# Issuing the shift rows' transfers from ScalarE in a decoder layer

### Which function is being tuned?

```python
x = _layernorm(x + sliding_window_attention(x, Wq, Wk, Wv, Wo))   # window 128, softmax over 2 blocks
x = _layernorm(x + experts(x, token_ids, ctx, ctx, ctx))          # 4 experts by token id, silu(g) * u
x = _layernorm(x + int8_linear(x, weight, bias))                  # rounded weights and rows
```

### What was edited?

The transfer of each unit's shift row leaves SyncE's program, whose wait for the copy stays. In ScalarE's program the row of unit 0 is issued before the value copies of token tile 6, that of unit 1 ahead of the loop over units, and that of unit u + 2 behind the exponential of unit u. Sizes, buffers and semaphores are the same.

```diff
@@ SyncE
             for u in range(NU):
 
-                _, i, heads, _ = unit(u)
+
                 sp.wait_ge(shift_copied, u + 1)
-                sp.dma_start(qs[SHIFT:SHIFT + 2, i, heads, :], shift_rows[:, u % 4, :]).then_inc(shift_stacked[u % 4], 16)
-
-
                 st, third = divmod(u + 1 - LEAD, US)
@@ ScalarE
             act.wait_ge(v_padded, 4)
+
+            def stack_shift(u):
+
+                _, i, heads, _ = unit(u)
+                act.wait_ge(shift_copied, u + 1)
+                act.dma_start(qs[SHIFT:SHIFT + 2, i, heads, :], shift_rows[:, u % 4, :]).then_inc(shift_stacked[u % 4], 16)
+
             for t in range(NT):
+                if t == 6:
+                    stack_shift(0)
                 act.wait_ge(v_done, t + 1)
...
+            stack_shift(1)
             for u in range(ALL_STEPS):
                 if u < NU:
                     exponentials(u)
+                if u + 2 < NU:
+                    stack_shift(u + 2)
                 if 2 <= u < STEPS and u % DU == 0:
                     copy_out(u // DU - 1)
```

### Where does the old version spend its time?

One profiled execution on the slowest core, in us unless ns is written; L12 is line 12 of the kernel. 1 busy time (PEld: TensorE's weight loads), 2 busy tenths in 40 slices (PEclk: granted clock), 3 DMA queues, 4 the chain that ended last, 5 costly groups with the idle time before them and its releaser, 6 DMA issues.

```text
span 246.4 us, 8951 instructions
## 1 busy us (share of the span) xinstructions
PE 196.0 (80%) x3856; PEld 146.2 (59%) x3856; DVE 154.2 (63%) x416; ACT 81.1 (33%) x106; POOL 42.5 (17%) x54
## 2 busy tenths in 40 slices
PE   8998820887758877679999987997899895998920
PEld 3346510765647666468777765875686763887700
DVE  3576630488728649743396499539956609579974
ACT  2465200452613623522282262229224340001010
POOL 7000000000000001300041032001511505257312
PEclk9999985599967989979999998999999999799975
DMA  6644636242571562510410230000001000100101
GB/s 188 203 138 144 197 122 197 84 122 82 159 228 54 153 191 65 182 45 3 135 64 3 72 130 4 3 3 3 4 3 46 4 0 0 43 0 4 43 0 43
DMA packets 14969, 19.50 MB, mean 79 GB/s; under 512 B 1747, under 2 KB 13139, under 8 KB 13779
## 3 DMA queue, kind: packets, MB, share of 16 engines
q1 hardware_dynamic: 13298, 17.88, 23.8%
q10 hardware_dynamic: 1632, 1.05, 1.4%
HBM read 14.55 MB, written 4.19 MB: 76 GB/s over the span
## 4 chain that ended last, share of the span: by engine, by line
PE 52%; DVE 14%; issue 13%; DMA 9%; SPq 7%; ACT 2%; POOL 1%; POOLq 0%; DVEq 0%; ACTq 0%
PE cb L983 9%; PE cb L994 9%; PE lg L824 7%; SPq L320 6%; PE obank L908 5%; DMA qs<-shift_rows 5%; DMA spread<-parts 4%; PE s_both L841 4%; PE lg L817 2%; PE obank L911 2%; DVE am L291 2%; PE obank L922 2%; PE s_own L824 2%; PE ca L775 1%; PE s_both L817 1%
## 5 line engine op out<-in xcount | busy, mean ns | idle before, releaser
L469 ACT ACTIVATE probs<-lg 128x1536 f32<-128x1536 f32 x32 | 46.4, 1450 | 96.5 <-PE lg L817 96.4
L561 DVE TENSOR_REDUCE negmax<-s_both 128x2 f32<-128x320 f32 x64 | 31.4, 490 | 54.3 <-PE s_both L817 51.6
L824 PE MATMUL lg<-qs,ks 74*32 74x160 bf16 (+4 forms) x1024 | 29.2, 229 | 13.0 <-DMA qs<-shift_rows 11.1
L416 POOL TENSOR_TENSOR rstd<-veps,half 128x2 f32<-128x2 f32 (+1 forms) x14 | 9.8, 700 | 158.1 <-DVE veps L642 158.1
L824 PEld LDWEIGHTS lg<-qs,ks 74*32 74x32 bf16 x1024 | 23.0, 103 | 16.6 <-DMA qs<-shift_rows 11.5
L841 PE MATMUL s_both<-ks,qs 72*32 72x160 bf16 x512 | 24.8, 249 | 4.2 <-DVE shift_rows L587 3.1
L908 PE MATMUL obank<-probs,v_aug 128*32 128x256 f32 x256 | 23.5, 417 | 2.8 <-DVE o_tok L599 1.2
L817 PE MATMUL lg<-tri,identb 128*32 128x128 bf16 x384 | 25.6, 234 | 0.0
L994 PE MATMUL cb<-ctx_sb,am 128*128 128x256 f32 x96 | 24.1, 406 | 1.6 <-DVE am L291 1.6
L561 DVE TENSOR_REDUCE negmax<-s_own 128x4 f32<-128x512 f32 x32 | 21.8, 681 | 4.6 <-PE s_own L817 4.5
L983 PE MATMUL cb<-xm,ctx_sb 128*128 128x256 f32 x96 | 23.9, 405 | 0.0
(11 more groups left out here) (141 smaller groups left out, 320.4 us busy)
## 6 DMA issues: line engine op xcount, KB each, us to landing
qs<-spread SPq DMA_DIRECT2D x24, 192.0 KB
ks<-spread SPq DMA_DIRECT2D x24, 192.0 KB
spread<-parts SPq DMA_DIRECT2D x48, 64.0 KB, 3.7
x_sb<-x SPq DMA_DIRECT2D x4, 256.0 KB, 4.1
ctx_sb<-ctxT SPq DMA_DIRECT2D x4, 256.0 KB, 5.3
y_out<-res SPq DMA_DIRECT2D x3, 256.0 KB, 2.1
xT_sb<-xT SPq DMA_DIRECT2D x2, 256.0 KB, 3.7
xT_sb<-xT SPq DMA_DIRECT2D x1, 512.0 KB, 6.4
```

The lines of the kernel that those rows point to most:

```text
L416: pool.tensor_tensor(rstd[:, k, tiles], veps[:, k, tiles], half[:, tiles], ALU.pow).then_inc(rstd_made, 1)
L469: nc.scalar.activation(probs[:, u % 3, :], lg[:, :, :].rearrange("p a b -> p (a b)"), ACT.Exp, scale=SCALE).then_inc(probs_made, 1)
L561: dve.tensor_reduce(dst, scores, AX.X, ALU.max, negate=True).then_inc(max_taken, 1)
L824: pe.matmul(place[g * Q4:(g + 1) * Q4, cols], stationary[:, g * Q4:(g + 1) * Q4], moving[:, cols], start=first, stop=False, skip_group_che ...
```

### What were the times without the change?

| | |
|---|---|
| median of 3 runs | 249.12 us (247.16 to 250.36) |
| the profiled execution | 248.68 us, span 246.4 us |
| TensorE matmul busy | 196.0 us (80%) |
| VectorE busy | 154.2 us (63%) |
| ScalarE busy | 81.1 us (33%) |
| waits of TensorE for the shift rows' transfer | 11.1 us in 2 waits |
| waits of SyncE's queue for the shift rows' copy | 84.7 us in 23 waits |

### Did it help?

Run time went down by 5.6%.

| | before | after |
|---|---|---|
| median | 248.66 us (4 runs, 247.16 to 250.36) | 235.66 us (4 runs, 234.52 to 238.87) |
| ratio | | 0.944 (95% interval 0.938 to 0.951) |
| profiled execution | 248.68 us, span 246.4 us | 236.74 us, span 234.6 us |
| mean granted clock | 0.911 | 0.950 |
| TensorE matmul busy | 196.0 us | 191.8 us |

What follows compares the result with a forecast made beforehand. The prediction took TensorE to be bound by unit 0's late shift row transfer where the change acts. Its terms: 249.1 - 9.2 + 1.5 - 2 - 1.5 + 2 = about 240 us, range 235 to 245.5.

Steps and rivals of the forecast that it cites:

- clock term: Slow matmuls after the idle stretch, 40 to 50 us at granted clock 0.54: about 2 of 7 us given back.
- The first wait: TensorE idle 9.66 us before the first logits at 43.06 us: they start 8.5 to 9.7 us earlier, 9.2 in the sum.
- Rows 1 and 2 beside the bulk loads: Rows of units 1 and 2 travel beside the stage 2 loads and may come late: 1.5 us taken off the gain.
- The second wait: TensorE's wait of the same kind at 89.47 us goes too: 1.47 us, 1.5 in the sum.
- TensorE is bound by one small transfer: Where the change acts, unit 0's shift row, copied at 28.66 us but issued at 37.37, holds TensorE idle for 9.66 us.
- ScalarE's 32 issues at 2 us: Issues of some 617 ns each on ScalarE delay copies or SiLU in a few places: 2 us charged against the gain.

### Why was the prediction right in direction and too small in size?

The forecast was 240 us, with 235 as its lower end; the kernel takes 235.66, and 234.8 by the ratio of 0.944 to the 248.66 before. The main cause of the 13.0 us: small row transfers no longer stand behind bulk loads and part writes in SyncE's one program. TensorE's waits for them fell from 11.1 to 1.4 us. Its other idle time grew by 2.1 us, so that all of it fell by 7.6 us, from 50.4 to 42.8. Matmul busy fell by 4.2 us, from 196.0 to 191.8, as the mean granted clock rose from 0.911 to 0.950. The two make the 11.8 us between the two profiles. The step of the prediction that failed is its clock term: 2 us were given back, 4.2 were measured.

- **The first wait: right.** The prediction said that row 0 (the shift row of unit 0), copied at 28.66 us but issued at 37.37, held the first logits, and that they would start 8.5 to 9.7 us earlier. They did so by 8.9 us. With rows 0 and 1 issued early by SyncE itself the first exponential started at 36.34 us, nearly as with the same two on ScalarE (35.90), so the place in the program held them and not the engine or its queue.
- **Rows 1 and 2 beside the bulk loads: right.** 1.5 us were taken off because these rows now travel beside the stage 2 loads; the lead over the kernel before fell by 1.8 us between units 1 and 2, with a wait of 1.19 us for row 2.
- **The second wait, 1.47 us at 89.47 us: right**, it is gone.
- **"TensorE is bound by one small transfer": too narrow.** With rows 0 and 1 alone moved the kernel took 244.43 us beside 248.37, since row 2 then waited for SyncE until 42.75 us and TensorE waited 5.19 us for it. With rows 0 to 2 moved it took 242.16, and with all of them 236.75, beside 249.82. The sum holds because the full change moves every row, but the later rows give 5.4 us and not the 1.5 us of their one wait: a TensorE that runs 7 us ahead meets rows that SyncE issues late, which it did not meet before (6.3 us in 4 waits against 2.2 in 2). A part of the 5.4 us, seen in stretches without such waits, is clock that may not be owed to the rows.
- **The clock: right in kind, mis-sized; this is the step that failed.** The prediction gave back 2 us for the slow matmuls right behind the first wait, and nothing for any later ones, though it also took away the wait at 89.47 us. Matmul busy fell by 4.2 us: 0.9 us between the exponentials of units 0 and 2, behind the first wait (granted clock 0.63 before, 1.00 after); 1.3 us between units 11 and 12, behind the second (0.56, then 1.00); 1.5 us between units 14 and 16 (0.94 and 0.81, then 1.00); 0.4 us between units 4 and 8; the rest is small. So the place that the prediction had priced gave about 1 us, and places that it had put at nothing gave the rest. Only 2.2 us stand behind the two removed waits, and 2.1 us in a second profile of the same kernel. Why the stretch at units 14 to 16 no longer ran slow is open: before, it followed a pause of 2.64 us that no wait explains, after, one of 1.77 us. The second profile had it fast too, but lost 2.6 us at units 12 to 14 and won 2.8 us behind unit 20, where no row was waited for on either side. So the size of the clock term beyond the 2.1 to 2.2 us is in part luck of the execution.
- **How far this closes the gap.** The clock term makes up 2.2 of the 2.7 us by which the change between the two profiled spans (11.8) exceeds the forecast one (249.1 - 240 = 9.1). The waits for rows fell by 9.7 us where the forecast had 9.2 (9.2 for the first, less 1.5 for rows 1 and 2, plus 1.5 for the second), and the other idle time grew by 2.1 where it had 2. What remains of the 4.3 us between 240 and 235.66 lies within the scatter of the runs (234.52 to 238.87).
- **Slow matmuls follow idle stretches, but not each of them.** 90 to 92 us of the kernel before, right behind the wait that ended at 89.47, ran at 0.53, near the lower level (0.50, 1.2 of 2.4 GHz). The Trainium skill, "TensorE: Matmul & The Clock Gate", Part 1, says that the idle array is gated to half of its full clock and that activity releases it; the trace agrees in this stretch. The same pause, though, left the clock at 1.00 in one profile of the new kernel (1.93 us, until 85.66) and was followed by 0.61 over 87 to 95 us in the other (1.94 us, until 86.89).
- **ScalarE's 32 issues at 2 us: about right**, 1.7 us by TensorE's longer waits for ScalarE's copies (o_sb 1.4, oT_sb 0.3), and 2.1 us by all of TensorE's other idle time. After unit 16 the lead stays at 11.3 to 11.9 us, so there they cost nothing. That this is no free resource is seen with a second transfer behind each row: 242.33 us beside 248.37, where the full change stands at 0.948 of before (235.4), so some 7 us more.

The Trainium skill, "DMA: Bandwidth & Descriptors", Issuing engines are not separate DMA queues, says that transfers from several engines share the same DMA engines and that a second issuer saves only sequencer time, usually small beside the transfer. Nothing here speaks against the first half: row 0 took 4.6 us from its issue to the logits on ScalarE's queue and 3.6 on SyncE's, both beside bulk traffic. The second differs in size here, and the measurement decides: row 0 stood 8.4 us in SyncE's program after its copy, more than the 5.65 us that it then took to land. And for rows 0 and 1 the time was won on SyncE's own program too, by putting them ahead.

Open: what TensorE's "issue" idle among the matmuls of unit 10's scores is, which lasts from 1.37 to 4.38 us in the eight profiles; how much of a doubled transfer's cost is ScalarE's time; why the clock stayed up at units 14 to 16; and whether an order of SyncE's program that puts all 32 rows ahead of the bulk transfers would do as well as ScalarE, which was tried for rows 0 and 1 only.

### What carries over to other kernels?

Compare the time when a small transfer's source is ready with the time when it is issued; if bulk transfers and their waits stand between the two in the issuer's program, put it ahead of them, or give it to an engine that reaches the point at the right time. Do so for all transfers of the kind: removing the first late one moves the wait to the next, and late ones that were hidden come into the open, so the single parts of such a change do not add up (by the medians 3.9 us for the first two rows and 1.0, inside the scatter, for the other 30, against 13). Charge an idle stretch of TensorE with its slow matmuls afterwards too, every removed one and not only the longest, and expect this term to vary from one execution to the next.

### What was not expected of the hardware?

- Idle time mostly came with a surcharge: between kernels that compute the same, matmul busy ran from 191.4 us (clock 0.958, all rows on ScalarE) to 196.3 us (clock 0.917, rows 0 and 1 alone on ScalarE). The slow stretches did not fall in the same places in two profiles of one kernel.
- TensorE pauses inside a group of matmuls without any wait that the profile shows, among those of unit 10's scores in all eight profiles, for 1.37 to 4.38 us, and such a pause is followed by a slow stretch too (0.50 at 70 to 75 us in the kernel before, whose pause of 3.71 us ended at 70.43).
- ScalarE's first row transfer took 1.24 us to issue and the next ones 0.62, in every kernel that issues rows from ScalarE.
